# Conv-preact layers on eight cores: second half of each output product moved ahead of the side products, its copy behind Mish of the taps

**Profile.** The page is one execution under the profiler, slowest core; times in us unless marked ns, Lnnn a source line. Parts: engine busy times, 40 slices in busy tenths (PEclk is TensorE's granted clock), DMA queues, the critical chain, the costliest instruction groups (busy, mean ns, idle before and its releaser), DMA issues.

```text
span 523.6 us, 7218 instructions; the slowest of 8 cores (521.6 to 523.6 us)
## 1 busy us (share of the span) xinstructions
PE 463.8 (89%) x2318; PEld 239.8 (46%) x2318; DVE 476.2 (91%) x577; ACT 402.9 (77%) x727; POOL 336.2 (64%) x229
## 2 busy tenths in 40 slices
PE   1008899999999999999999899999999999998995
PEld 1007565665566544454443344444444444444342
DVE  3779999999999999999999999999999999997375
ACT  1315698888888998787888879888888888857664
POOL 0601357777777688868788686888888788763100
PEclk9998999999999999999999899999999999999998
DMA  7995043232334922443344210555555555333897
GB/s 204 330 332 190 1 101 101 60 102 63 97 64 135 266 62 61 101 101 93 89 105 102 61 22 16 101 102 100 101 100 101 101 101 102 46 49 50 138 350 292
DMA packets 19125, 61.45 MB, mean 117 GB/s; under 512 B 2320, under 2 KB 2320, under 8 KB 19088
## 3 DMA queue, kind: packets, MB, share of 16 engines
q1 hardware_dynamic: 12384, 44.96, 27.1%
q0 software_dynamic: 6336, 15.73, 20.5%
q10 hardware_dynamic: 368, 0.30, 0.2%
HBM read 43.16 MB, written 25.17 MB: 130 GB/s over the span
## 4 chain that ended last, share of the span: by engine, by line
PE 62%; DVE 15%; issue 8%; ACT 7%; DMA 4%; SPq 2%; POOL 0%; DVEq 0%; ACTq 0%; POOLq 0%
PE psA L807 22%; PE psOL L863 16%; DVE psY L1106 8%; PE psOL L807 5%; PE psOL L874 4%; DVE psS L1121 4%; DMA X<-in_x_dram 4%; SPq L355 2%; ACT xh L454 2%; PE psY L1021 2%; PE psB L1021 2%; PE psOL L1021 2%; ACT ob L535 2%; PE psB L841 1%; PE psB L842 1%
## 5 line engine op out<-in xcount | busy, mean ns | idle before, releaser
L1106 DVE SCALAR_TENSOR_TENSOR psY<-xh,vectors,psY 128x1024 f32<-128x1024 f32 x171 | 219.5, 1284 | 1.1
L1121 DVE SCALAR_TENSOR_TENSOR psS<-side,vectors,psS 128x512 f32<-128x512 f32 (+2 forms) x256 | 183.3, 716 | 4.7 <-ACT psS L491 1.6
L1328 POOL TENSOR_TENSOR X<-X,ob 128x512 f32<-128x512 f32 x62 | 80.7, 1302 | 90.1 <-ACT ob L535 87.8
L1349 POOL TENSOR_TENSOR zl<-zl 128x1024 f32<-128x1024 f32 x53 | 128.2, 2419 | 7.1 <-ACT zl L480 3.5
L863 PE MATMUL psOL<-wm,packed 128*128 128x512 f32 x252 | 120.2, 600 | 1.4 <-issue 1.3
L807 PE MATMUL psA<-hi,w2p 128*128 128x512 f16 (+7 forms) x324 | 93.4, 353 | 0.0
L807 PE MATMUL psA<-hi,wa 128*128 128x304 f16 (+9 forms) x312 | 85.3, 314 | 0.7 <-POOL wa L1297 0.7
L480 ACT ACTIVATE zl<-xh,vectors 128x1024 f32<-128x1024 f32 x77 | 83.3, 1140 | 3.2 <-DVE psY L1106 2.3
L535 ACT ACTIVATE ob<-psOL,vectors 128x512 f32<-128x512 f32 x62 | 42.6, 687 | 40.7 <-PE psOL L863 40.7
L1323 POOL TENSOR_TENSOR lo<-X,hi 128x1024 f16<-128x1024 f32 x32 | 68.2, 2135 | 6.2 <-ACT hi L572 3.5
L863 PEld LDWEIGHTS psOL<-wm,packed 128*128 128x128 f32 x252 | 45.5, 191 | 39.0 <-issue 34.4
(11 more groups left out here) (220 smaller groups left out, 723.5 us busy)
## 6 DMA issues: line engine op xcount, KB each, us to landing
X<-in_x_dram SPq DMA_DIRECT2D x48, 512.0 KB, 5.5
out_dram<-X SPq DMA_DIRECT2D x31, 512.0 KB, 4.1
out_dram<-X POOLq DMA_DIRECT2D x16, 512.0 KB, 6.3
hi<-in_x_dram POOLq DMA_DIRECT2D x28, 256.0 KB, 5.8
X<-in_w_t_dram SPq DMA_DIRECT2D x2, 640.0 KB, 20.8
X<-in_w_t_dram SPq DMA_DIRECT2D x2, 512.0 KB, 19.7
packed<-in_weights_dram SPq DMA_DIRECT2D x1, 640.0 KB, 20.4
out_dram<-X SPq DMA_DIRECT2D x2, 256.0 KB, 2.8
```

Source lines behind the costliest of these rows:

```text
L1106: V.scalar_tensor_tensor(out=rows_of(tap_y), in0=xh[:, 8 * j + dy:8 * j + dy + 8, dx:dx + W], scalar=kk[i % 2][:, TAPS + k:TAPS + k + 1], ...
L1121: V.scalar_tensor_tensor(out=side_y(n), in0=side[:, 8 * j + dy:8 * j + dy + 8, dx:dx + side_width(n)], scalar=kk[i % 2][:, k:k + 1], in1=s ...
L1328: P.tensor_tensor(half(n, t), half(n, t), ob[:, t, :], ALU.add).then_inc(x1_ready, 1)
L1349: P.tensor_tensor(products[0], products[0], products[k], ALU.add).then_inc(base_summed if last else part_summed, 1)
```

**Timings so far.**

| what | before |
|---|---|
| median of 3 runs | 526.7 us (525.81 to 526.85) |
| profiled execution, own time | 525.56 us |
| span of its slowest core, core 1 (all cores) | 523.6 us (521.6 to 523.6) |
| TensorE busy | 463.8 us, 89% |
| VectorE busy | 476.2 us, 91% |
| ScalarE busy | 402.9 us, 77% |
| GpSimd busy | 336.2 us, 64% |
| granted TensorE clock, per core | 0.990 (core 1) to 0.999 |

**Computes.**

```python
# layer 0
g  = group_norm(x)                                  # 32 groups
xh = w_in @ g + b_in                                # 128 -> 256 channels
kernels = mlp(mean(xh))                             # one 3x3 kernel per image and channel
y  = depthwise_conv3x3(xh, kernels, padding=1)      # 256 channels
y  = y * tanh(softplus(y))                          # Mish
x  = x + w_out @ y + b_out                          # 256 -> 128 channels
# layer 1
g  = group_norm(x)
xf = fftshift(fft(g, axis=1)) * freq_mask           # over channels
x  = x + relu(real(ifft(ifftshift(amp_w @ xf.real + amp_b + 1j * (phase_w @ xf.imag + phase_b)))))
```

**Change tried.** Three engines' orders are changed; no instruction is added, left out or resized.

- TensorE: half 1 of the output product of strip n - 1 is made ahead of the two side products of strip n + 2, where it was made behind them (in slot 30 and before; slot 31 is as it was).
- ScalarE: half 1 is copied in the same slot, behind Mish of the taps and ahead of the side copies, where it was the first thing of the next slot.
- GpSimd: its own tap product (slots 1 to 8) comes ahead of the residual of half 1 at the start of a slot.

```diff
--- before.py
+++ after.py
@@ -618,8 +618,6 @@
             def slot(n):
                 b, s, m = n // STRIPS, n % STRIPS, n - LAG1
                 build = b < B - 1
-                if n >= 2:
-                    copy_out(n - 2, 1)
                 if m >= 1:
                     relu(m - 1, 1)
                 if s == 10 and build:
@@ -677,6 +675,8 @@
                     relu(m, 0)
                 if n > 0:
                     mish_taps(n)
+                if 1 <= n < N - 1:
+                    copy_out(n - 1, 1)
                 if n + 2 < N:
                     for t in range(2):
                         evacuate_side(n + 2, t)
@@ -972,13 +972,13 @@
                     layer1(m, 0)
                 if m >= 1:
                     layer1(m, 1)
+                if 1 <= n < N - 1:
+                    product_out(n - 1, 1)
                 if n + 2 < N:
                     for t in range(2):
                         product_side(n + 2, t)
                 if m == 0:
                     layer1(m, 1)
-                if n >= 1:
-                    product_out(n - 1, 1)
 
             for n in range(N):
                 slot(n)
@@ -1373,10 +1373,10 @@
             def slot(n):
                 b, s, m = n // STRIPS, n % STRIPS, n - LAG1
                 build = b < B - 1
+                if pool_made(n + 1):
+                    tap_product(n + 1)
                 if n >= 2:
                     residual(n - 2, 1)
-                if pool_made(n + 1):
-                    tap_product(n + 1)
                 if 2 <= n < N - 2:
                     cast(n + 2)
                 if m >= 1:
```

**Forecast.** VectorE bounds until about 285 us and TensorE from 338 us, with neither full at 285 to 312 us. Gains of 0.6 us at 180 us and 1.9 us in that passage sum to 2.5 us: 524.2 us, range 522.2 to 526.3.

**After the run.** About level: a run takes 0.50% more time than it did.

The changed kernel takes 529.11 us (median), the kernel before in the same job 526.58 us; the ratio is 1.0050, with a 95% interval of 1.0038 to 1.0063: about 2.6 us slower. The forecast was 524.2 us (522.2 to 526.3), faster. One of the five executions of the changed kernel took 602.68 us, with cores 0 to 3 at a granted clock of 0.83, and the ratios here leave such executions out, so that they differ a little from the quotient of the medians.

A forecast was written before the change was run, and what follows sets the result against it.

The forecast's parts named there:

- nothing elsewhere: Outside 180 us and the 285 to 312 us passage: no gain, as VectorE has 0.11 us idle per slot or TensorE is full.
- Step 1: Ahead of the side products: TensorE's wait for the copy of xh goes, 13.1 us in 21 slots, mostly off the path.
- Step 2: At 180 us: ScalarE's products start about 0.6 us earlier, taking most of VectorE's 0.71 us wait; 0.6 us gained.
- Step 3: Passage from VectorE's to TensorE's bound, 285 to 312 us: TensorE waits of 0.99, 0.47 and an assumed 0.5 us go; 1.9 us.
- The wait of VectorE of 0.84 us at 299 us: At 299 us: ScalarE's earlier start was to take some of this wait; no separate size in the sum.
- the upside the forecast left out of its sum: In the passage, 285 to 312 us: the clock of 0.94 may rise with fewer gaps; not counted.
- Step 4: 20 VectorE-bound slots: half 1 waits for half 0's copy, about 0.1 us later each, 528.5 us; chance of slower 0.08.

**Why the prediction was wrong.**

**Main cause.** The change made the kernel 2.6 us slower because the earlier copy of half 1 let GpSimd start its residual and its cast just ahead of VectorE's last and first instructions of a slot, and VectorE was held until GpSimd was through. At slot 19 a small write of VectorE took 1.15 us for 0.28 and its first tap 3.17 us for 1.29; at slot 12 the first tap took 1.95 for 1.29. The slots grew by 0.87 + 1.88 + 0.66 = 3.4 us on the engine that sets the pace there, and on three cores 2.4 us more went with TensorE's lower clock. The sum closes: with GpSimd held back, every core took 413.2 to 413.3 us from VectorE's first tap in slot 0 to that in slot 31; 3.4 and 2.4 more make the 419.05 us of the changed kernel's slowest core. The kernel before took 415.05 us on a core with its clock up and 416.09 on its slowest, so the new orders by themselves gave back 1.8 to 2.8 us (2.3 by the ratio). The cause was shown from both sides: with GpSimd made to wait for the first tap from slot 10 on and all else of the change kept, the ratio to the kernel before went from 1.0050 to 0.9957 (a kernel that differs from the changed one only in slots 1 to 8 had 1.0051 in the same job as the latter); and the kernel before, with two instructions added on GpSimd at slot 19 and nothing else, went to 1.0055.

**The step that failed: "nothing elsewhere".** The forecast's sum had 0.6 us at 180 us, 1.9 us in the passage to layer 1 and nothing elsewhere. It took VectorE's durations as fixed, asked only what VectorE waits for, and put GpSimd's earlier start at no cost, without a reason. The runs showed 3.4 us there. A held instruction isn't listed as a wait; it is a longer one. The kernel before already had the signs. On GpSimd, a residual that came behind the first tap of slot 12 took 2.05 us for 1.28, at no cost, since GpSimd had slack. On VectorE itself, the first tap of slot 14 took 2.06 us for 1.29 on all eight cores, behind another residual (it does so in every kernel tried here, the fastest one too; whether those 0.8 us can be won back was not tried):

```profile
237.54 1.27 POOL L1328 TENSOR_TENSOR X<-X,ob 128x512 f32<-128x512 f32 x1
237.84 2.06 DVE L1106 SCALAR_TENSOR_TENSOR psY<-xh,vectors,zl 128x1024 f32<-128x1024 f32 x1 [0.62 <-ACT wm L511]
```

The Trainium skill, page SBUF — State Buffer, section Who interferes with whom, says that a VectorE instruction with two SBUF inputs contends with a GpSimd instruction that reads SBUF, and calls the port pair that the two share an exclusive lock. The trace agrees for GpSimd's tensor_tensor: the first tap reads `xh` and `zl`, both in SBUF, and is held (3.17 us), while the other taps, which read one operand from PSUM, kept 1.28 us with GpSimd at work. It does not agree for GpSimd's tap product, a tensor_scalar that reads `xh`: a first tap that begins 0.8 us into one of 2.86 us takes 1.44 us and ends before it does. That the port is what holds VectorE is the page's account; the runs show only who is held, by what, and for how long.

**Step 1, TensorE's wait of 13.1 us ahead of the side products goes: right.** 0.9 us of it are left. That this is nearly off the path was right as well, and so was that nothing changes where TensorE is bound: slots 22 to 30 together changed by less than 0.1 us. The new wait for the copy of half 0 came to 9.6 us and is off the path: with it in place, and GpSimd held back, the kernel is faster than before.

**Step 2, 0.6 us less at 180 us: right.** VectorE's wait there fell from 0.71 or 0.81 us to 0.15, and slot 9 went from 14.0 to 14.1 us to 13.5. The other early slots gave a further 0.5 us or so, which the forecast had at nothing, so that slots 0 to 9 take 134.9 us for 136.1.

**Step 3, 1.9 us in the passage to layer 1, from TensorE's waits of 0.99, 0.47 and an assumed 0.5 us: mis-sized.** With GpSimd held back, slots 17 to 21 together give 0.4 us against a core of the kernel before whose clock had stayed up (66.13 to 65.72 us). The waits of 0.99 and 0.47 us did go, and one of 1.05 us just ahead of them that the forecast had not listed, but VectorE sets the pace there and hands most of it back. The wait of VectorE of 0.84 us at 299 us, of which the forecast wanted some, stood only on the three cores of the kernel before whose clock had fallen. On those three cores, the slowest one among them, slot 18 was 0.8 to 1.15 us longer than on the others (the slowest has a granted clock of 0.94 over 285 to 312 us); with GpSimd held back this happened on none. That is the upside the forecast left out of its sum, and it made up for the mis-sized term: the new orders with GpSimd held back are worth 0.43% (0.26 to 0.60%), 2.3 us. That this is close to the 2.5 us forecast is luck, since it came by parts other than those named.

**Step 4, the strongest way to the other side: right in direction, wrong in cause.** It had half 1 wait for the copy of half 0 and so VectorE's slots grow by about 0.1 us in each of 20 slots, to 528.5 us (20 times 0.1 on 526.7 would be 528.7). The measured 529.1 us are near it by luck. Slots 15 to 17 are unchanged (13.3, 13.0, 13.0 us); the growth is 0.7, 0.9 and 1.9 us in three slots.

**TensorE's clock made it worse on some cores.** Behind the long first tap of slot 19, ScalarE waited 3.7 us for it, Mish of the side columns came late, and TensorE stood idle for 2.9 us ahead of the output product. The gap is there on all eight cores (2.87 to 2.89 us), and all show slot 19 longer; on five it lasts 14.8 us, on three (0, 2 and 5) 16.5 to 16.6, and slots 20 and 21 take 0.6 us more there. The difference is in the granted clock. Core 0 of the changed kernel, behind the gap (length, then busy us of TensorE, its loads, VectorE, ScalarE, GpSimd; clock; DMA):

```profile
312.00:314.00 2.00, 0.00 (x0) 0.00 (x0) 2.00 (x3) 0.90 (x2) 1.90 (x1) 0.89 0.00 0
314.00:316.00 2.00, 1.69 (x2) 0.84 (x3) 1.97 (x3) 1.89 (x5) 1.96 (x1) 0.50 0.00 0
316.00:318.00 2.00, 2.00 (x4) 0.64 (x3) 2.00 (x4) 1.39 (x4) 0.40 (x1) 0.50 0.00 0
318.00:320.00 2.00, 2.00 (x6) 0.84 (x5) 1.93 (x3) 1.40 (x3) 1.05 (x1) 0.50 0.00 0
320.00:322.00 2.00, 2.00 (x6) 0.98 (x5) 0.88 (x2) 1.19 (x3) 0.22 (x1) 0.90 0.00 0
```

and core 4, with the same gap:

```profile
312.00:314.00 2.00, 0.84 (x2) 0.49 (x3) 1.96 (x3) 1.42 (x3) 1.86 (x2) 1.00 0.00 0
314.00:316.00 2.00, 1.96 (x7) 0.71 (x6) 2.00 (x3) 2.00 (x5) 1.26 (x1) 1.00 0.00 0
316.00:318.00 2.00, 1.85 (x5) 0.57 (x5) 1.97 (x3) 2.00 (x6) 1.01 (x1) 1.00 0.00 0
```

On core 0 the clock is at 0.50, the lower of its two levels (1.2 of 2.4 GHz), from 314 to 320 us, on core 4 it stays at 1.00. The Trainium skill, page TensorE: Matmul & The Clock Gate, section What's actually happening, has these two levels for the clock gate, set by how busy the array has recently been; these rows agree, with 0.50 behind a gap and 1.00. The metric takes the slowest core, so the 2.4 us of clock (1.7 in slot 19, 0.6 behind it) count in full: from the first tap of slot 0 to that of slot 31, core 0 takes 419.05 us after and core 1 416.09 before, 3.0 us apart, while on core 4 the two kernels are 1.6 us apart. On cores 3 and 6 the clock fell behind the held tap of slot 12 instead and cost 1.5 us in slots 12 and 13. That the gap follows from the held tap is shown by the changed kernel with GpSimd held back, where no core had it; that the clock alone makes the 2.4 us is read from cores that run the same program, and was not tried by a run of its own.

**What to carry to other kernels.**

When a change starts an engine earlier, list what it will then run beside. VectorE instructions with two operands in SBUF, and GpSimd's with two (its residual and its cast here), are worth checking pair by pair at the slot borders: the first to start runs at full length (1.27 and 2.13 us) and the other is held, so let the engine that sets the pace go first. To see it in a profile, compare durations of one form of instruction (1.29 against 3.17 us), not waits; and one wait on a semaphore can keep the slack engine behind at no cost (529.1 us became about 524.3, the ratio of 0.9957 times 526.6).

**What the runs showed of the hardware that was not expected.**

- The hold works both ways and for the rest of the running instruction, in one pair at one border: VectorE's first tap 1.95 us for 1.29 behind a residual, and GpSimd's cast 3.12 us for 2.13 behind that tap.
- The length of a hold can be worked out. In the profiled executions of all six kernels, 116 first taps began while a tensor_tensor of GpSimd (residual, cast or filler) had 0.1 us or more to run; each ended 1.09 to 1.19 us behind the end of that instruction, 1.09 in 106 of them. A tap that is not held takes 1.29 us, so the hold is the overlap less 0.2 us: 0.86 us of overlap gave 0.66, and 2.08 gave 1.88.
- GpSimd's tensor_scalar with one tensor operand (its tap product, 2.86 us) didn't hold a first tap that began inside it in this way: the tap took 1.29 us in 96 of 168 cases and at most 1.68 in the rest.
- A short VectorE write that waited for GpSimd's residual got in when it ended, while the cast behind it had already started and then held the next VectorE instruction for its whole length (1.15, then 3.17 us). With two fillers (3.74 us together) the pattern was the same (0.80, then 2.94 us).
- The write of `lpt` (128 x 128 float32, one tensor operand, SBUF to SBUF) is held as well as the two-operand tap. The same section of the page SBUF — State Buffer of the Trainium skill counts this kind of instruction (tensor_scalar) among those that can enter a two-port mode and then contend; the trace agrees that it is held, with 1.15 us for 0.28, and doesn't show in which mode it ran.
- A TensorE gap of 2.9 us was followed by the lower clock on three cores of eight and left five at the upper one, the same program on all.
- Besides 1.00 and 0.50, the granted clock stood at 0.81 for 22 to 26 us, from 497 to 502 us on, on some of cores 4 to 7 in three of the four experiments, and the stretch behind slot 31 took 61.1 to 61.9 us there for 57.6 to 59.4 in the kernels before and after. No run here shows what brings it on.
